# Moving high parts ahead of a normalised block, and moments behind an addition, in stage 4 of a graph kernel

## The chip, the cores and the metric

The kernel runs on one core of one Trainium2 chip. The metric is the device time of one execution in microseconds (us). The kernel before takes 534.47 us, the median of 3 runs (533.65 to 534.49).

The names of the engines in the profile are PE (TensorE), DVE (VectorE), ACT (ScalarE), POOL (GpSimd) and SP (the queue that issues most transfers).

## The reference

The inputs are `x` (2048 x 512) and `adj` (2048 x 2048, mostly zeros, a positive diagonal), both float32, and the small parameters of a quantised layer.

```python
# layer 0: quantised graph convolution, residual, layer norm
support   = relu(quant(x) @ quant(weight))          # 2048 x 512
support_q = quant(support)
x1 = layernorm(x + adj @ support_q)

# layer 1: normalised adjacency applied twice, residual, layer norm
A    = (adj + adj.T) * 0.5 + I
dinv = rowsum(A) ** -0.5                            # 0 where the sum is 0
B    = dinv[:, None] * A * dinv[None, :]
y    = (adj @ B) @ x1                               # called as Coefficient2=adj, A=adj
out  = layernorm(x1 + y)
```

## The kernel before

All five engines run one program each, written out by hand; semaphores join them, and nothing is reordered: an engine that waits for one instruction holds everything that stands behind it.

The 2048 rows are 16 blocks of 128. Every large product is made from 16-bit halves: a value is split into a high part (float16) and a low part (what the high part leaves), and the products of the parts are added up in PSUM. TensorE's stages are:

1. `support = x @ weight` (line 1020).
2. Turning `adj` over, into `at_hi` and `at_lo` (line 1037).
3. `adj @ support_q` (line 1064): block `m` of 16 gives row block `m` of layer 0. The last four blocks, m = 12 to 15, are PE's last work ahead of stage 4.
4. `u = B @ x1` (line 1135, `times_z`): 32 pairs `n`. A pair is two row blocks of `adj` by a quarter of its columns (`G = n // 8`, `p = n % 8`). PE does 24 matmuls in a pair, 12 for each half, and starts a half when its low part is there (`b_done`).
5. `y = adj @ u` (line 1157), 816 matmuls, and then the last layer norm.

What stage 4 needs from the other engines for pair `n`:

- SP loads `adj`'s pair into `sa[n % 2]` (`load_pair`, line 281). It waits for the low parts of pair n - 2, which free that buffer.
- DVE's `add(n)`: two instructions over 1024 columns (lines 782 and 786) add the transposed high and low part to `sa`; some pairs also have a diagonal to add (line 794).
- ACT's `b_high(n)`: two instructions (line 530), one for each half, make the high parts in `bb[n % 2]`. They wait for `add(n)` and for PE to have used the half of pair n - 2 (`b_used`).
- DVE's `b_low(n)`: two instructions (line 802) make the low parts from `sa` and the high parts.

The last four blocks of layer 0, m = 12 to 15, are finished in the same stretch (`J` is 4, `NZD` is 12):

- DVE's `moments(m)`: residual sum (line 770), statistics (773), mean and variance (775). The sum goes into one of two buffers `ts`, so it waits until ACT has read block m - 2 (`zh_done`).
- POOL's `rstd(m)`: three instructions on one column (lines 401, 404 and 406).
- ACT's `x1_out(m)`: the normalised block in float32 (line 497) and its high part (line 509). It waits for `rstd(m)`.
- POOL's `z_low(m)`: the low part of the block (line 414), and then `store(m)` (line 418). POOL does them before `rstd(m + 1)`, in the order written.

The last blocks' high and low parts go to `z` and are the second operand of PE's pairs 6 and 7. Pairs from 8 on also wait for the PSUM banks that `moments(12)` to `moments(15)` read.

Of the kernel before, what the change touches and what calls it, by code (L numbers as in the profile page):

```python
# [26 lines left out]
def build(nc, x, adj, sf, weight, wgt_alpha, act_alpha, act_alpha2, out):  # L27
# [3 lines left out]
    J = 4  # L31
# [4 lines left out]
    NZD = NB - J  # L36
# [13 lines left out]
    with ExitStack() as ctx:  # L50
# [178 lines left out]
        def y_bank(b):  # L229
            return TB + b if b < J else b % J  # L230
# [207 lines left out]
        def _(act):  # L438
# [61 lines left out]
            def x1_out(m):  # L500

                normalise(m)
                i = m % 2
                if m >= NZD:
                    for j in range(J):
                        act.wait_ge(tr_lo[NS - 1, j], 16)
                elif m >= 2:
                    act.wait_ge(st_z[i], 16 * (m // 2))
                nc.scalar.activation(z_home(m)[:, 0, :], ts[:, i, :], ACT.Identity, scale=rv[:, i, 1:2],
                                     bias=rv[:, i, 2:3]).then_inc(zh_done, 1)  # L510

            def b_high(n):

                act.wait_ge(dg_done, 1)
                if n < 2:
                    for i in range(2):
                        act.wait_ge(st_z[i], 16 * (NZD // 2))
                if n % H // 2 == n // H:
                    act.wait_ge(diag, 4 * (n // H) + 2 * (n % 2) + 2)
                else:  # L520
                    act.wait_ge(add2, n + 1)
                for kk in range(2):
                    if n >= 2:
                        g, last = (n - 2) // H, (n - 2) % H == H - 1 and kk == 1
                        if last:
                            act.wait_ge(u_ready, J * (g + 1))
                        else:
                            act.wait_ge(b_used, 2 * (n - 2) + kk + 1 - g)
                    k = 2 * (n % H) + kk
                    nc.scalar.activation(bb[:, n % 2, 0, kk, :], sa[:, n % 2, kk, :], ACT.Copy,  # L530
                                         scale=dk[:, k:k + 1]).then_inc(bh_done, 1)

            def u_high(i):

                act.wait_ge(u_ready, i + 1)
                nc.scalar.activation(u_home(i)[:, 0, :], ps[:, u_bank(i), :], ACT.Copy,
                                     scale=eu[:, i:i + 1]).then_inc(uh_done, 1)
# [70 lines left out]
            b_high(0)  # L608
            b_high(1)
            for n in range(2, NP):  # L610
                if n < 2 + J:
                    x1_out(NZD + n - 2)
                b_high(n)
                G, p = n // H, n % H
                if G > 0 and 1 <= p < 1 + J:
                    u_high(J * (G - 1) + p - 1)
# [8 lines left out]
        def _(dve):  # L625
# [17 lines left out]
            def clip_x(b, blocks):  # L643

                for g, (first, _) in enumerate(LOADS):
                    if first == b:
                        dve.wait_ge(ld_x[g], 16)
                v = xr[:, b:b + blocks, :]
                nc.vector.tensor_scalar(v, v, pinv[:, ALPHA_A:ALPHA_A + 1], 1.0, ALU.mult,
                                        ALU.min).then_inc(x_clip, blocks)  # L650
# [103 lines left out]
            def moments(m):  # L754

                i = m % 2
                dve.wait_ge(ld_xe[i], 16 * (m // 2) + 16)
                if m < NB:
                    if m % J == 0:
                        dve.wait_ge(ct_done, 2 * (m // J) + 2)  # L760
                    if m >= 2:
                        dve.wait_ge(zh_done, m - 1)
                    dve.wait_ge(x2_ready, m + 1)
                    src, scale, freed, count = ps[:, m % J, :], c2[:, m // J:m // J + 1], x2_free, m + 1
                else:
                    b = m - NB
                    dve.wait_ge(ln_out, m - 1)
                    dve.wait_ge(x5_ready, b + 1)
                    src, scale, freed, count = ps[:, y_bank(b), :], c4[:, b // J:b // J + 1], x5_free, b + 1
                nc.vector.scalar_tensor_tensor(out=ts[:, i, :], in0=src, scalar=scale, in1=xe[:, i, :],  # L770
                                               op0=ALU.mult, op1=ALU.add).then_inc(freed, 1)
                dve.wait_ge(freed, count)
                nc.vector.bn_stats(bst[:, 0:6], ts[:, i, :]).then_inc(bs_done, 1)
                dve.wait_ge(bs_done, m + 1)
                nc.vector.bn_aggr(mv[:, i, :], bst[:, 0:6]).then_inc(mv_done, 1)  # L775

            def add(n):

                G, p = n // H, n % H
                dve.wait_ge(ld_sa[n % 2], 16 * (n // 2) + 16)  # L780
                v = sa[:, n % 2, :, :]
                nc.vector.scalar_tensor_tensor(out=v, in0=at_hi[:, 2 * p:2 * p + 2, G * F:(G + 1) * F],  # L782
                                               scalar=inv_a[:, G:G + 1], in1=v,
                                               op0=ALU.mult, op1=ALU.add).then_inc(add1, 1)
                dve.wait_ge(add1, n + 1)
                nc.vector.scalar_tensor_tensor(out=v, in0=at_lo[:, 2 * p:2 * p + 2, G * F:(G + 1) * F],  # L786
                                               scalar=inv_a[:, G:G + 1], in1=v,
                                               op0=ALU.mult, op1=ALU.add).then_inc(add2, 1)
                if p // 2 == G:
                    dve.wait_ge(add2, n + 1)  # L790
                    for kk in range(2):
                        c = (2 * p + kk - J * G) * P
                        d = sa[:, n % 2, kk, c:c + P]
                        nc.vector.scalar_tensor_tensor(out=d, in0=ident[:, :], scalar=2.0, in1=d, op0=ALU.mult,
                                                       op1=ALU.add).then_inc(diag, 1)

            def b_low(n):

                for kk in range(2):
                    k = 2 * (n % H) + kk  # L800
                    dve.wait_ge(bh_done, 2 * n + kk + 1)
                    nc.vector.scalar_tensor_tensor(out=bb[:, n % 2, 1, kk, :], in0=sa[:, n % 2, kk, :],  # L802
                                                   scalar=dk[:, k:k + 1], in1=bb[:, n % 2, 0, kk, :], op0=ALU.mult,
                                                   op1=ALU.subtract).then_inc(b_done, 1)

            def u_low(i):

                dve.wait_ge(uh_done, i + 1)
                nc.vector.scalar_tensor_tensor(out=u_home(i)[:, 1, :], in0=ps[:, u_bank(i), :], scalar=eu[:, i:i + 1],
                                               in1=u_home(i)[:, 0, :], op0=ALU.mult,  # L810
                                               op1=ALU.subtract).then_inc(u_free, 1)
# [123 lines left out]
            b_low(1)  # L935
            for n in range(2, NP):
                G, p = n // H, n % H
                if n < 2 + J:
                    moments(NZD + n - 2)
                add(n)  # L940
                if G > 0 and 2 <= p < 2 + J:
                    u_low(J * (G - 1) + p - 2)
                b_low(n)
# [257 lines left out]
```

## Time and profile before

| | before |
|---|---|
| median of 3 runs | 534.47 us |
| the profiled execution's own time | 533.89 us |
| its span | 532.0 us |
| PE busy | 517.0 us (97%) |
| PE weight loads busy | 268.7 us (50%) |
| DVE busy | 320.5 us (60%) |
| ACT busy | 189.1 us (36%) |
| POOL busy | 102.2 us (19%) |
| mean granted TensorE clock | 0.996 of full |

The span is the stretch from the first to the last instruction; the execution's own time is 1.89 us longer. The end of a matmul is modelled: one is given as 0.38 us long, though the next starts 0.216 us after it, so where PE waits is read from the gaps between its groups, not from the share of busy time. The page's chain that ended last is PE for 58% of the span: 31% in stage 5 (line 1157) and 26% in stage 4 (line 1135).

### The profile page before, as it was taken

What the parts mean: (1) busy time and instruction counts of PE and PEld (TensorE: products, weight loads), DVE (VectorE), ACT (ScalarE), POOL (GpSimd) and SP (SyncE); (2) the same over time, 40 slices, a digit from 0 to 9 for tenths busy, and PEclk for the clock granted to TensorE, in tenths of its full rate; (3) what the DMA queues carried; (4) which work ended last, traced back from release to release, by engine and by line L of the source; (5) the groups of instructions that cost most, each with busy time, mean ns of one, the idle gap of its engine ahead of it and who ended that gap; (6) DMA issues with size and microseconds to landing.
All of it is one profiled execution on the core that took longest, in us unless ns stands there. A gap on an engine that the chain in (4) does not pass through costs nothing.

```text
span 532.0 us, 6706 instructions
## 1 busy us (share of the span) xinstructions
PE 517.0 (97%) x2586; PEld 268.7 (50%) x2586; DVE 320.5 (60%) x482; ACT 189.1 (36%) x345; POOL 102.2 (19%) x185
## 2 busy tenths in 40 slices
PE   7999999999999997899999999999999999999996
PEld 6688656555554443344444444444444444444444
DVE  5897788987797885789989878842031211121122
ACT  3688767888462324323333324311011010000000
POOL 2554000544245545300000000000011010010001
PEclk9999999999999999899999999999999999999999
DMA  8900545739499661332333232303022112112111
GB/s 299 400 13 1 192 164 172 285 127 288 179 208 281 244 217 62 117 119 81 117 118 104 95 117 82 119 1 118 1 79 80 39 51 69 41 39 79 40 41 39
DMA packets 35688, 65.45 MB, mean 123 GB/s; under 512 B 11080, under 2 KB 11336, under 8 KB 35528
## 3 DMA queue, kind: packets, MB, share of 16 engines
q1 hardware_dynamic: 33264, 57.55, 33.5%
q0 software_dynamic: 2240, 7.34, 3.6%
q8 instruction: 20, 0.33, 0.3%
q10 hardware_dynamic: 152, 0.13, 0.1%
q14 instruction: 12, 0.10, 0.1%
HBM read 50.33 MB, written 11.53 MB: 116 GB/s over the span
## 4 chain that ended last, share of the span: by engine, by line
PE 58%; DVE 0%; ACT 0%; POOLq 0%; DVEq 0%; issue 0%; POOL 0%
PE ps L1157 31%; PE ps L1135 26%; DVE bb L802 0%; ACT bb L530 0%; POOLq L50 0%; DVE x1t L964 0%; DVE lnb L954 0%; DVEq L50 0%; DVE bst L957 0%; DVE mv L959 0%; POOL rv L433 0%
## 5 line engine op out<-in xcount | busy, mean ns | idle before, releaser
L1135 PE MATMUL ps<-nat,bb 128*128 128x512 f16 x768 | 168.0, 382 | 5.2 <-DVE bb L802 5.2
L1135 PEld LDWEIGHTS ps<-nat,bb 128*128 128x128 f16 x768 | 75.4, 98 | 97.7 <-DVE bb L802 6.2
L770 DVE SCALAR_TENSOR_TENSOR lnb<-ps,c,lnb 128x512 f32<-128x512 f32 x31 | 23.2, 747 | 130.5 <-PE ps L1157 130.2
L1064 PE MATMUL ps<-q_u,at_hi 128*128 128x512 f16 x256 | 97.0, 379 | 0.0
L1064 PE MATMUL ps<-q_u,at_lo 128*128 128x512 f16 x256 | 97.0, 379 | 0.0
L497 ACT ACTIVATE x1t<-lnb,rv 128x512 f32<-128x512 f32 x31 | 25.2, 812 | 188.9 <-POOL rv L406 188.9
L530 ACT ACTIVATE bb<-sa,dk 128x512 f16<-128x512 f32 x64 | 43.7, 715 | 96.6 <-DVE sa L786 44.2
L1157 PE MATMUL ps<-q_u,at_hi 128*128 128x512 f16 (+2 forms) x272 | 76.7, 366 | 0.0
L1157 PE MATMUL ps<-nat,at_hi 128*128 128x512 f16 (+2 forms) x272 | 76.7, 366 | 0.0
L802 DVE SCALAR_TENSOR_TENSOR bb<-sa,dk,bb 128x512 f16<-128x512 f32 x64 | 47.9, 777 | 27.5 <-ACT bb L530 27.2
L399 POOL TENSOR_TENSOR rv<-mv,cst 128x1 f32<-128x1 f32 x15 | 2.9, 191 | 280.8 <-DVE mv L775 280.8
L1157 PE MATMUL ps<-q_u,at_lo 128*128 128x512 f16 (+2 forms) x136 | 49.5, 366 | 0.0
L1157 PE MATMUL ps<-nat,at_lo 128*128 128x512 f16 (+2 forms) x136 | 49.5, 366 | 0.0
L731 DVE SCALAR_TENSOR_TENSOR at_lo<-ps,s_a,at_hi 128x512 f16<-128x512 f32 x56 | 39.3, 745 | 10.5 <-ACT at_hi L474 10.5
L474 ACT ACTIVATE at_hi<-ps,s_a 128x512 f16<-128x512 f32 x56 | 37.9, 684 | 18.6 <-PE ps L1037 10.4
L782 DVE SCALAR_TENSOR_TENSOR sa<-at_hi,inv_a,sa 128x1024 f32<-128x1024 f16 x32 | 40.8, 1276 | 3.6 <-DMA sa<-in_adj_dram 3.6
L786 DVE SCALAR_TENSOR_TENSOR sa<-at_lo,inv_a,sa 128x1024 f32<-128x1024 f16 x32 | 41.9, 1310 | 1.1
L1157 PEld LDWEIGHTS ps<-q_u,at_hi 128*128 128x128 f16 x272 | 26.3, 98 | 29.6
L1157 PEld LDWEIGHTS ps<-nat,at_hi 128*128 128x128 f16 x272 | 26.3, 98 | 29.3
L699 DVE TENSOR_REDUCE rmax<-nat 128x1 f32<-128x1024 f32 x32 | 37.5, 1209 | 1.7 <-DMA nat<-in_adj_dram 1.6
L1064 PEld LDWEIGHTS ps<-q_u,at_lo 128*128 128x128 f16 x256 | 25.1, 98 | 26.4
L1064 PEld LDWEIGHTS ps<-q_u,at_hi 128*128 128x128 f16 x256 | 25.1, 98 | 25.9
(111 smaller groups left out, 485.9 us busy)
## 6 DMA issues: line engine op xcount, KB each, us to landing
nat<-in_adj_dram SPq DMA_DIRECT2D x32, 512.0 KB, 7.8
sa<-in_adj_dram SPq DMA_DIRECT2D x32, 512.0 KB, 3.6
lnb<-in_x_dram SPq DMA_DIRECT2D x16, 256.0 KB, 3.7
x_scratch<-x1t POOLq DMA_DIRECT2D x16, 256.0 KB, 3.8
lnb<-x_scratch SPq DMA_DIRECT2D x16, 256.0 KB, 2.7
out_dram<-x1t SPq DMA_DIRECT2D x15, 256.0 KB, 2.0
at_hi<-in_x_dram SPq DMA_DIRECT2D x3, 1024.0 KB, 13.0
z_scratch<-bb POOLq DMA_DIRECT2D x12, 256.0 KB, 4.5
```

Source lines behind the costliest of these rows:

```text
L474: nc.scalar.activation(at_hi[:, k, S * F:(S + 1) * F], ps[:, TB + k % 4, :], ACT.Copy, scale=s_a[:, S:S + 1], accum_out=colsum[:, k, S:S + ...
L497: nc.scalar.activation(x1t[:, i, :], ts[:, i, :], ACT.Identity, scale=rv[:, i, 1:2], bias=rv[:, i, 2:3]).then_inc(ln_out, 1)
L530: nc.scalar.activation(bb[:, n % 2, 0, kk, :], sa[:, n % 2, kk, :], ACT.Copy, scale=dk[:, k:k + 1]).then_inc(bh_done, 1)
L699: nc.vector.tensor_reduce(rmax[:, h * J + j:h * J + j + 1], nat[:, j, h * (N // 2):(h + 1) * (N // 2)], AX.X, ALU.max, apply_absolute_valu ...
L731: nc.vector.scalar_tensor_tensor(out=at_lo[:, k, S * F:(S + 1) * F], in0=ps[:, TB + k % 4, :], scalar=s_a[:, S:S + 1], in1=at_hi[:, k, S * ...
L770: nc.vector.scalar_tensor_tensor(out=ts[:, i, :], in0=src, scalar=scale, in1=xe[:, i, :], op0=ALU.mult, op1=ALU.add).then_inc(freed, 1)
L782: nc.vector.scalar_tensor_tensor(out=v, in0=at_hi[:, 2 * p:2 * p + 2, G * F:(G + 1) * F], scalar=inv_a[:, G:G + 1], in1=v, op0=ALU.mult, o ...
L786: nc.vector.scalar_tensor_tensor(out=v, in0=at_lo[:, 2 * p:2 * p + 2, G * F:(G + 1) * F], scalar=inv_a[:, G:G + 1], in1=v, op0=ALU.mult, o ...
L802: nc.vector.scalar_tensor_tensor(out=bb[:, n % 2, 1, kk, :], in0=sa[:, n % 2, kk, :], scalar=dk[:, k:k + 1], in1=bb[:, n % 2, 0, kk, :], o ...
L1064: mm = nc.tensor.matmul(ps[:, m % J, :], a[:, k, m * P:(m + 1) * P], q_sb[:, k, :], start=(k == 0 and a is at_hi), stop=(k == NB - 1 and a ...
L1135: mm = nc.tensor.matmul(ps[:, u_bank(i), :], bb[:, n % 2, a, kk, j * P:(j + 1) * P], z[:, k, t, :], start=(k == 0 and a + t == 0), stop=(k ...
L1157: mm = nc.tensor.matmul(out, a[:, k, b * P:(b + 1) * P], u[:, t, c], start=(k == order[0] and a is at_hi and t == 0), stop=(k == order[-1] ...
```

## The change

For the pairs 2 to 5 alone, ACT makes `b_high(n)` ahead of `x1_out(12 + n - 2)` instead of behind it. On DVE, `moments` of the blocks 13, 14 and 15 stand one place earlier: between `add(n)` and `b_low(n)` of the pairs 2, 3 and 4, where before they stood behind `b_low(n)`. `moments(12)` stays ahead of `add(2)`. No instruction is added or taken out, and PE, POOL and SP have the same instructions in the same order.

```diff
@@ block.scalar
             b_high(0)
             b_high(1)
             for n in range(2, NP):
+                b_high(n)
                 if n < 2 + J:
                     x1_out(NZD + n - 2)
-                b_high(n)
                 G, p = n // H, n % H
                 if G > 0 and 1 <= p < 1 + J:
                     u_high(J * (G - 1) + p - 1)
@@ block.vector
             b_low(1)
             for n in range(2, NP):
                 G, p = n // H, n % H
-                if n < 2 + J:
-                    moments(NZD + n - 2)
+                if n == 2:
+                    moments(NZD)
                 add(n)
+                if n < 1 + J:
+                    moments(NZD + n - 1)
                 if G > 0 and 2 <= p < 2 + J:
                     u_low(J * (G - 1) + p - 2)
                 b_low(n)
```

DVE's program before, from the low parts of pairs 0 and 1 to the addition of pair 3. L770, L773 and L775 are `moments`, L782 and L786 `add`, L802 `b_low`; the tile `lnb` holds `ts`.

```order
L802 SCALAR_TENSOR_TENSOR bb<-sa,dk,bb 128x512 x4
L770 SCALAR_TENSOR_TENSOR lnb<-ps,c,lnb 128x512
L773 BN_STATS bst<-lnb 128x6
L775 BN_AGGR mv<-bst 128x2
L782 SCALAR_TENSOR_TENSOR sa<-at_hi,inv_a,sa 128x1024
L786 SCALAR_TENSOR_TENSOR sa<-at_lo,inv_a,sa 128x1024
L802 SCALAR_TENSOR_TENSOR bb<-sa,dk,bb 128x512 x2
L770 SCALAR_TENSOR_TENSOR lnb<-ps,c,lnb 128x512
L773 BN_STATS bst<-lnb 128x6
L775 BN_AGGR mv<-bst 128x2
L782 SCALAR_TENSOR_TENSOR sa<-at_hi,inv_a,sa 128x1024
L786 SCALAR_TENSOR_TENSOR sa<-at_lo,inv_a,sa 128x1024
```

DVE's program in the change, from the same place to the addition of pair 3.

```order
L802 SCALAR_TENSOR_TENSOR bb<-sa,dk,bb 128x512 x4
L770 SCALAR_TENSOR_TENSOR lnb<-ps,c,lnb 128x512
L773 BN_STATS bst<-lnb 128x6
L775 BN_AGGR mv<-bst 128x2
L782 SCALAR_TENSOR_TENSOR sa<-at_hi,inv_a,sa 128x1024
L786 SCALAR_TENSOR_TENSOR sa<-at_lo,inv_a,sa 128x1024
L770 SCALAR_TENSOR_TENSOR lnb<-ps,c,lnb 128x512
L773 BN_STATS bst<-lnb 128x6
L775 BN_AGGR mv<-bst 128x2
L802 SCALAR_TENSOR_TENSOR bb<-sa,dk,bb 128x512 x2
L782 SCALAR_TENSOR_TENSOR sa<-at_hi,inv_a,sa 128x1024
L786 SCALAR_TENSOR_TENSOR sa<-at_lo,inv_a,sa 128x1024
```

The low parts of pair 2 stand behind the moments of block 13 now; the pairs 3 and 4 have it the same way, and pair 5 has no moments near it.

ACT's program before, from the high parts of pairs 0 and 1 (L530) to those of pair 3. L497 and L509 are `x1_out`.

```order
L530 ACTIVATE bb<-sa,dk 128x512 x4
L497 ACTIVATE x1t<-lnb,rv 128x512
L509 ACTIVATE nat<-lnb,rv 128x512
L530 ACTIVATE bb<-sa,dk 128x512 x2
L497 ACTIVATE x1t<-lnb,rv 128x512
L509 ACTIVATE nat<-lnb,rv 128x512
L530 ACTIVATE bb<-sa,dk 128x512 x2
```

ACT's program in the change, from the high parts of pairs 0, 1 and 2 to those of pair 4.

```order
L530 ACTIVATE bb<-sa,dk 128x512 x6
L497 ACTIVATE x1t<-lnb,rv 128x512
L509 ACTIVATE nat<-lnb,rv 128x512
L530 ACTIVATE bb<-sa,dk 128x512 x2
L497 ACTIVATE x1t<-lnb,rv 128x512
L509 ACTIVATE nat<-lnb,rv 128x512
L530 ACTIVATE bb<-sa,dk 128x512 x2
```

Each pair's high parts have come one normalised block forward: those of pair 3 stand behind block 12 and not behind block 13, and those of pair 6 are now the first behind block 15, where before those of pair 5 were.

## Rows read from the trace of the kernel before

**Rows 1.** The chain that ended last: start, length, what.

```profile
221.22 140.03 PE ps L1135 x648
```

**Rows 2.** Timeline of PE, stage 4's start: start, length, what, count, [idle before <-releaser].

```profile
188.07 20.88 PE L1135 MATMUL ps<-nat,bb 128*128 128x512 f16 x96
212.27 7.04 PE L1135 MATMUL ps<-nat,bb 128*128 128x512 f16 x24 [3.31 <-DVE bb L802]
221.22 29.09 PE L1135 MATMUL ps<-nat,bb 128*128 128x512 f16 x134 [1.91 <-DVE bb L802]
```

**Rows 3.** PE by stretches: stretch, us, busy (x count), granted clock, DMA share, GB/s.

```profile
188.07:208.95 20.88, 20.88 (x97) 1.00 0.48 159
212.27:219.31 7.04, 7.04 (x24) 0.76 0.34 112
```

**Rows 4.** Timeline of ACT, pairs 2, 3 and 6.

```profile
193.45 0.72 ACT L530 ACTIVATE bb<-sa,dk 128x512 f16<-128x512 f32 x1 [0.66 <-PE ps L1135]
...
199.89 0.81 ACT L497 ACTIVATE x1t<-lnb,rv 128x512 f32<-128x512 f32 x1 [5.72 <-POOL rv L406]
...
201.32 1.32 ACT L530 ACTIVATE bb<-sa,dk 128x512 f16<-128x512 f32 x2
...
224.43 1.33 ACT L530 ACTIVATE bb<-sa,dk 128x512 f16<-128x512 f32 x2 [3.89 <-issue]
```

**Rows 5.** Timeline of DVE, pairs 2 and 3, and the low parts of pairs 6 and 7.

```profile
190.53 1.28 DVE L786 SCALAR_TENSOR_TENSOR sa<-at_lo,inv_a,sa 128x1024 f32<-128x1024 f16 x1
...
194.21 0.75 DVE L802 SCALAR_TENSOR_TENSOR bb<-sa,dk,bb 128x512 f16<-128x512 f32 x1 [0.17 <-ACT bb L530]
194.88 0.74 DVE L770 SCALAR_TENSOR_TENSOR lnb<-ps,c,lnb 128x512 f32<-128x512 f32 x1
...
196.49 1.25 DVE L782 SCALAR_TENSOR_TENSOR sa<-at_hi,inv_a,sa 128x1024 f32<-128x1024 f16 x1
197.78 1.29 DVE L786 SCALAR_TENSOR_TENSOR sa<-at_lo,inv_a,sa 128x1024 f32<-128x1024 f16 x1
202.05 1.87 DVE L802 SCALAR_TENSOR_TENSOR bb<-sa,dk,bb 128x512 f16<-128x512 f32 x2 [2.99 <-ACT bb L530]
...
225.18 1.42 DVE L802 SCALAR_TENSOR_TENSOR bb<-sa,dk,bb 128x512 f16<-128x512 f32 x2 [0.84 <-ACT bb L530]
...
229.95 1.42 DVE L802 SCALAR_TENSOR_TENSOR bb<-sa,dk,bb 128x512 f16<-128x512 f32 x2 [0.84 <-ACT bb L530]
```

**Rows 6.** Timeline of POOL in stage 4.

```profile
201.56 1.16 POOL L414 TENSOR_TENSOR nat<-x1t,nat 128x512 f16<-128x512 f32 x1 [1.70 <-ACT nat L509]
...
205.63 1.12 POOL L401 TENSOR_SCALAR rv<-mv 128x1 f32<-128x1 f32 x1 [2.35 <-DVE mv L775]
206.83 1.61 POOL L404 TENSOR_TENSOR rv<-rv,nhalf 128x1 f32<-128x1 f32 x1
...
210.51 1.16 POOL L414 TENSOR_TENSOR nat<-x1t,nat 128x512 f16<-128x512 f32 x1 [1.70 <-ACT nat L509]
```

**Rows 7.** Timeline of POOL in stage 3, one turn of the same ring.

```profile
157.82 1.16 POOL L414 TENSOR_TENSOR bb<-x1t,bb 128x512 f16<-128x512 f32 x1 [1.70 <-ACT bb L509]
...
160.43 0.56 POOL L404 TENSOR_TENSOR rv<-rv,nhalf 128x1 f32<-128x1 f32 x1
...
163.06 1.16 POOL L414 TENSOR_TENSOR bb<-x1t,bb 128x512 f16<-128x512 f32 x1 [1.70 <-ACT bb L509]
```

**Rows 8.** Timeline of DVE in stage 3, beside POOL's L414.

```profile
157.35 0.74 DVE L770 SCALAR_TENSOR_TENSOR lnb<-ps,c,lnb 128x512 f32<-128x512 f32 x1
...
163.21 2.09 DVE L786 SCALAR_TENSOR_TENSOR sa<-at_lo,inv_a,sa 128x1024 f32<-128x1024 f16 x1
```

**Rows 9.** Timeline of SP: the issue of x's block 13 and of pair 3.

```profile
170.71 0.61 SPq L262 DMA_DIRECT2D lnb<-in_x_dram  x1
...
189.06 0.43 SPq L281 DMA_DIRECT2D sa<-in_adj_dram  x1
```

**Rows 10.** Line 281 (pair loads) from 180 to 215 us: landing.

```profile
DMA to landing us min/median/max: 3.6/4.1/5.2
```

## The prediction

> **What bounds the kernel now.** I read the chain that ended last first, to see from when on PE alone sets the end. It is PE without a break from 221.22 us, for the 648 matmuls that are left of stage 4 and then for stage 5 [rows 1]. So whatever makes PE finish stage 4 earlier is gained one for one, and nothing done on another engine after 221.22 us can shorten the kernel.
>
> Second, PE's timeline just ahead of that point. Stage 4 begins at 188.07 us and its first four pairs, 96 matmuls, run through in 20.88 us. Then PE waits 3.31 us, does pair 4 in 7.04 us, and waits 1.91 us for pair 5; both waits are for DVE's low parts, line 802 [rows 2]. Third, the granted clock of these stretches: 1.00 in the first four pairs, 0.76 in pair 4, which explains why its 24 matmuls take 7.04 us [rows 3].
>
> The steady pace is 140.03 / 648 = 0.2161 us a matmul [rows 1], 5.19 us a pair. All 768 matmuls at this pace take 165.96 us, so stage 4 would end at 188.07 + 165.96 = 354.03 us, against 221.22 + 140.03 = 361.25 us. **7.22 us is all that can be won here**: 3.31 and 1.91 us of waiting, 7.04 - 5.19 = 1.85 us of slow clock, and 0.15 us of small change.
>
> Fourth, who is late, on ACT and DVE. DVE has pair 3's addition done at 197.78 + 1.29 = 199.07 us, and then waits 2.99 us for ACT's high parts [rows 5]. ACT has waited 5.72 us for POOL's line 406 and does block 13 (from 199.89 us) before those high parts (201.32 us) [rows 4]. POOL in turn waited 2.35 us for DVE's moments [rows 6]. It is a circle: moments, rstd on POOL, normalised block, high parts, low parts, next moments. It goes round once in 210.51 - 201.56 = 8.95 us [rows 6], while PE uses up a pair in 5.19 us. PE's lead over it lasts four pairs.
>
> **The change, part by part.** It cuts the circle in two places: the high parts of pair n no longer wait for the block beside it, and the moments no longer wait for the low parts. What is left are two chains, and I follow both against the times at which PE wants a pair when it never stops: 188.07 + 5.19 n, that is 203.6, 208.8, 214.0, 219.2 and 224.4 us for pairs 3 to 7.
>
> *Pair 2.* The addition ends at 190.53 + 1.28 = 191.81 us [rows 5]. Moments of block 13 now follow at once; they take 194.88 to 196.49, 1.61 us [rows 5], and end at 193.4. Their input was issued at 170.71 us [rows 9], twenty microseconds before, so no wait is added there. ACT's second high part still waits for PE to leave pair 0, to 193.45 us, and ends at 194.17 [rows 4]. So the moments lie wholly in time in which DVE waited anyway, and pair 2's low parts end at 194.21 + 0.75 = 194.96 us as before [rows 5]. Cost nothing.
>
> *DVE's chain from there.* An addition takes 199.07 - 196.49 = 2.58 us. Pairs 3 and 4 have moments between, 1.61 us, in which ACT makes the high parts (1.32 us for both [rows 4]), so DVE no longer waits for them. Pairs 5 to 7 have no moments, and wait 0.84 us as pairs 6 and 7 do now [rows 5]. Low parts take 4.77 (229.95 - 225.18) - 0.84 - 2.58 = 1.35 us, the first half ready 0.75 us after the start [rows 5]. And each pair from 3 to 6 meets one of POOL's `z_low`, which now falls into an addition. What that costs the DVE instruction beside it lies between nothing (line 770 ran beside POOL's line 414 at 157.82 us and took its usual 0.74 us, but it has PSUM as one input) and the whole 1.16 us of line 414 [rows 5 to 8]. For the addition itself there is a row: 2.09 us beside line 414 at 163.06, against 1.28 us alone, 0.81 us more [rows 5, 7, 8]; I take 0.81.
>
> First half of the low parts ready, wanted:
> pair 3: 194.9 + 2.6 + 0.8 + 1.6 + 0.75 = 200.7, wanted 203.6
> pair 4: 201.3 + 3.4 + 1.6 + 0.75 = 207.1, wanted 208.8
> pair 5: 207.7 + 3.4 + 0.84 + 0.75 = 212.7, wanted 214.0
> pair 6: 213.3 + 3.4 + 0.84 + 0.75 = 218.3, wanted 219.2
> pair 7: 218.9 + 2.6 + 0.84 + 0.75 = 223.1, wanted 224.4
>
> Every pair is in time, the tightest by 0.9 us. With 1.16 us for each of the four meetings pair 6 comes 1.4 us later, at 219.7, half a microsecond late; with nothing it is 4 us early. After that DVE needs 4.77 us for a pair against 5.19, as it does today from 221 us on with less lead (225.18 + 0.75 against a start of pair 6 at 226.4), and PE does not wait there.
>
> *The ACT and POOL chain.* `b_high(n+1)` still stands behind `x1_out(12 + n - 2)`, so the blocks must not come too slowly. Block 12 now runs behind pair 2's high parts: it ends at 194.17 + 1.43 = 195.6 us (1.43 is 201.32 - 199.89 [rows 4]), about 3.5 us later than before, and POOL's `z_low(12)`, store and `rstd(13)` are all queued behind it. One turn of this ring (z_low, store, rstd, x1_out) takes 163.06 - 157.82 = 5.24 us in stage 3, with one store more in it [rows 7]. In stage 4 it takes 8.95 - 2.35 = 6.60 us once the wait for moments is out [rows 6]; that wait goes, since moments come earlier now. The difference is POOL's own operations, 1.61 us for a power that took 0.56 [rows 6, 7]. I take 6.6. Block 15 is then out at 195.6 + 3 x 6.6 = 215.4 us, and pair 6's first low part 0.72 + 0.75 us later, 216.9 us, before the 219.2 at which it is wanted. Upper end: `z_low` itself held by one more addition instruction, 6.6 + 1.29 = 7.9 us, gives 219.3 + 1.5 = 220.8 us, 1.6 us late.
>
> The Trainium skill (SBUF — State Buffer, "Who interferes with whom") says that a VectorE instruction with two SBUF inputs and a GpSimd instruction that reads SBUF lock each other out for a whole instruction, whichever started first. The trace agrees in both directions (1.61 for 0.56 us on POOL, 2.09 for 1.28 us on DVE). It speaks against this change, since it puts additions and low parts of several pairs back to back beside POOL; its extreme is the last rival.
>
> *Transfers.* SP's queue is not reordered. A pair's load is issued when the low parts of the pair two before are done, and lands 3.6 to 5.2 us later [rows 10]. Pair 3 is issued at 189.06 us [rows 9] and there by 194.3 at the latest; it is wanted at 194.9. Pairs 4, 5 and 6, from the table: 195.0, 201.3 and 207.7 plus 5.2, wanted 201.3, 207.7, 213.3. Hidden, by 0.4 us at the least. The blocks' parts for PE's pairs 6 and 7 are ready one `z_low` after block 15, about 217 us, and the last is wanted in pair 7.
>
> **Sum.** Both waits go, and with them the slow clock behind the first: -7.22 us. The profiled execution took 533.89 us, so 526.7 us; the median of the runs shown is 534.47, 0.6 us above it, so 527.2 us for the median.
>
> **Rivals.**
> (a) *A short wait is left at pair 6.* The ring takes 7.9 us, or DVE is held for longer or more often than in the table. Price 1.6 us; the wait of 1.91 us before was followed by full clock, 24 matmuls further on nothing is slow [rows 1, 2], so there is no clock loss: 534.47 - 5.6 = 528.9 us. For it: only 0.9 us of spare on DVE's chain. Against: it needs every meeting at its worst.
> (b) *The slow clock comes anyway.* Then only 3.31 + 1.91 + 0.15 = 5.4 us are won: 529.1 us. For it: only that one phase at 0.76 is seen in the stage. Against: it begins right behind the longest wait [rows 2, 3]. The Trainium skill (TensorE: Matmul & The Clock Gate, Part 1) has the clock halved by idleness, and by that it goes with the wait.
> (c) *The circle is not cut.* POOL still turns in 8.95 us because moments come no earlier in effect: block 15 at 222.5, pair 6 at 223.9, a wait of 4.7 us, and 1.85 us of slow clock behind it. 0.7 us are left, 533.8 us, no measurable change. Against: moments no longer have low parts ahead of them.
> (d) *Slower: POOL is locked out.* Each of the four operations of a turn is held by a whole DVE instruction: 5.24 + 4 x 1.29 = 10.4 us a turn. Block 15 is out at 226.8, pair 6 starts at 228.3, a wait of 9.1 us, plus 1.85 us of slow clock, less the 7.22 us: 3.7 us slower, 538.2 us. It decides from 9.2 us a turn on, where the wait and the slow clock eat up the 7.22 us. For it: the lock is in the rows, and ACT's queue now puts pairs 3 to 6 behind the blocks 12 to 15. Against: the moments and waits of DVE, 1.6 and 0.84 us in each pair, leave POOL free.
>
> **How the numbers follow.** Forecast 0.73 (own range 526.3 to 528.0), (a) 0.13, (b) 0.04, (c) 0.05, (d) 0.05. A difference of 0.2%, 1.1 us, is what can be told from none here. Faster is forecast, (a) and (b): 0.90. Same is (c): 0.05. Slower is (d): 0.05. The range goes from 526.3 (the lowest run, 533.65, less 7.22, rounded down) to 529.8, above (a) and (b), and leaves out (c) and (d).
>
> **What would show it.** PE in stage 4 as one piece from 188 us, 768 matmuls in about 166 us, the granted clock at 1.00 throughout, and the chain that ended last PE alone from stage 3 on. DVE's line 802 without waits of 2.99 us, 0.84 at most. POOL's line 414 at a pitch of 5.2 to 6.6 us. Some line 782 or 786 of about 2.1 us. I am wrong if PE waits for line 802 at pair 5 or 6 for over 1 us, if the pitch on POOL is 8 us or more, or if a pair's load ends a wait of line 782.

## The result: 7.9 us faster, with the profile of the changed kernel

| | before | with the change |
|---|---|---|
| median | 534.08 us (4 runs, 533.65 to 534.49) | 526.20 us (4 runs, 525.81 to 526.41) |
| the profiled execution's own time | 533.89 us | 526.41 us |
| its span | 532.0 us | 524.6 us |
| PE busy | 517.0 us | 515.8 us |
| mean granted TensorE clock | 0.996 | 0.998 |

The ratio is 0.9852, with a 95% interval of 0.9835 to 0.9869. Five more runs of the change gave a median of 526.22 us. The forecast said 527.2 us and a range of 526.3 to 529.8 us, so the time fell 0.1 us below the range. That miss is smaller than the noise: the interval of the ratio is 525.3 to 527.1 us on this base. The gain was 7.9 us against the 7.22 forecast.

The chain that ended last, in the profile of the change (start, length, what):

```profile
188.05 165.76 PE ps L1137 x768
353.81 165.89 PE ps L1159 x816
```

The timeline of PE there has the same stage as one piece:

```profile
187.89 165.92 PE L1137 MATMUL ps<-nat,bb 128*128 128x512 f16 x768
```

The two waits of [rows 2] are gone, and stage 5 starts at 353.81 us instead of 361.25: 7.44 us earlier. Stage 4 itself began 0.18 us earlier (187.89 against 188.07) and is 7.26 us shorter (165.92 against 173.18). Behind it both profiles have the same 170.8 us. So of the 7.44 us between these two profiles, 7.26 lie in the stretch that the prediction named; the 0.18 us of an earlier start come from ahead of it, where the two kernels have the same program.

DVE in the change (start, length, engine, line, tiles, count, [idle before <-releaser]):

```profile
193.30 1.47 DVE L802 SCALAR_TENSOR_TENSOR bb<-sa,dk,bb 128x512 f16<-128x512 f32 x2
194.69 1.28 DVE L782 SCALAR_TENSOR_TENSOR sa<-at_hi,inv_a,sa 128x1024 f32<-128x1024 f16 x1
196.00 2.06 DVE L786 SCALAR_TENSOR_TENSOR sa<-at_lo,inv_a,sa 128x1024 f32<-128x1024 f16 x1
197.99 0.74 DVE L770 SCALAR_TENSOR_TENSOR lnb<-ps,c,lnb 128x512 f32<-128x512 f32 x1
...
199.59 1.38 DVE L802 SCALAR_TENSOR_TENSOR bb<-sa,dk,bb 128x512 f16<-128x512 f32 x2
200.89 1.28 DVE L782 SCALAR_TENSOR_TENSOR sa<-at_hi,inv_a,sa 128x1024 f32<-128x1024 f16 x1
202.20 2.06 DVE L786 SCALAR_TENSOR_TENSOR sa<-at_lo,inv_a,sa 128x1024 f32<-128x1024 f16 x1
...
205.79 1.38 DVE L802 SCALAR_TENSOR_TENSOR bb<-sa,dk,bb 128x512 f16<-128x512 f32 x2
...
211.29 1.43 DVE L802 SCALAR_TENSOR_TENSOR bb<-sa,dk,bb 128x512 f16<-128x512 f32 x2 [0.84 <-ACT bb L530]
...
216.85 1.42 DVE L802 SCALAR_TENSOR_TENSOR bb<-sa,dk,bb 128x512 f16<-128x512 f32 x2 [0.84 <-ACT bb L530]
```

The wait of 2.99 us for the high parts in [rows 5] is nowhere; for pairs 3 and 4 line 802 follows the moments without a wait. Line 786 takes 2.06 us in four pairs, 3 to 6, each time beside POOL's line 414 (`z_low`).

POOL in the change: `z_low` of block 13 beside the addition of pair 4, what follows it, and `z_low` of block 14 beside the addition of pair 5:

```profile
201.04 2.14 POOL L414 TENSOR_TENSOR nat<-x1t,nat 128x512 f16<-128x512 f32 x1 [1.91 <-ACT nat L509]
...
203.83 0.48 POOL L401 TENSOR_SCALAR rv<-mv 128x1 f32<-128x1 f32 x1
204.39 0.56 POOL L404 TENSOR_TENSOR rv<-rv,nhalf 128x1 f32<-128x1 f32 x1
...
207.24 2.14 POOL L414 TENSOR_TENSOR nat<-x1t,nat 128x512 f16<-128x512 f32 x1 [1.91 <-ACT nat L509]
```

A turn now takes 207.24 - 201.04 = 6.20 us against 8.95 [rows 6], and POOL no longer waits for moments ahead of line 401. The power on line 404 is back at 0.56 us from 1.61 [rows 6], since it now falls beside moments and not beside an addition. Instead `z_low` takes 2.14 us in two of the four blocks, 1.43 and 1.50 in the others, where it took 1.16.

The rows show how both come to be late. `z_low` starts at 201.04 us, inside line 782 (200.89 to 202.17), and ends at 203.18, 1.01 us after line 782 does. Line 786 starts at 202.20 and ends at 204.26, 1.08 us after `z_low` does. It looks like a queue of three: the subtraction behind the first addition, the second addition behind the subtraction. The other three meetings, from 195.55, 207.24 and 213.43 us, have the same two distances within 0.02 us.

ACT in the change, pair 4's high parts and block 14 behind them:

```profile
204.34 1.33 ACT L530 ACTIVATE bb<-sa,dk 128x512 f16<-128x512 f32 x2 [3.45 <-DVE sa L786]
205.58 0.80 ACT L497 ACTIVATE x1t<-lnb,rv 128x512 f32<-128x512 f32 x1
```

The high parts wait for the addition alone now, and the block starts behind them without a wait of its own.

### The profile page after: what moved, and what is told of

Same layout as the page of the kernel before. It is cut to its first block, busy times and chain, and to the rows that moved or that the text cites. A ratio compares the mean times of both kernels' runs of the same rounds, so it can differ in the third digit from the quotient of the medians.

```text
span 524.6 us, 6706 instructions
## 1 busy us (share of the span) xinstructions
PE 515.8 (98%) x2586; PEld 269.5 (51%) x2586; DVE 321.7 (61%) x482; ACT 189.4 (36%) x345; POOL 100.2 (19%) x185
## 4 chain that ended last, share of the span: by engine, by line
PE 93%; ACT 2%; DVE 2%; POOL 1%; issue 1%; POOLq 0%; DVEq 0%; ACTq 0%
PE ps L1159 32%; PE ps L1137 32%; PE ps L1066 18%; PE ps L1022 5%; PE ps L1039 4%; PE ps L976 1%; PE ps L1005 1%; ACT dump L466 1%; ACT at_hi L474 1%; ACT bb L509 0%; DVE at_lo L694 0%; DVE at_lo L689 0%; POOL bb L414 0%; ACT x1t L497 0%; DVE at_lo L731 0%
## 5 line engine op out<-in xcount | busy, mean ns | idle before, releaser
L1137 PE MATMUL ps<-nat,bb 128*128 128x512 f16 x768 | 165.9, 379 | 0.0
L770 DVE SCALAR_TENSOR_TENSOR lnb<-ps,c,lnb 128x512 f32<-128x512 f32 x31 | 23.2, 747 | 130.9 <-PE ps L1159 130.3
L497 ACT ACTIVATE x1t<-lnb,rv 128x512 f32<-128x512 f32 x31 | 25.1, 810 | 165.4 <-POOL rv L406 165.4
L530 ACT ACTIVATE bb<-sa,dk 128x512 f16<-128x512 f32 x64 | 44.0, 717 | 112.3 <-DVE sa L786 68.9
L802 DVE SCALAR_TENSOR_TENSOR bb<-sa,dk,bb 128x512 f16<-128x512 f32 x64 | 46.2, 748 | 19.3 <-ACT bb L530 19.2
L731 DVE SCALAR_TENSOR_TENSOR at_lo<-ps,s_a,at_hi 128x512 f16<-128x512 f32 x56 | 39.3, 744 | 10.5 <-ACT at_hi L474 10.5
L786 DVE SCALAR_TENSOR_TENSOR sa<-at_lo,inv_a,sa 128x1024 f32<-128x1024 f16 x32 | 44.2, 1382 | 1.1
L474 ACT ACTIVATE at_hi<-ps,s_a 128x512 f16<-128x512 f32 x56 | 37.9, 684 | 18.2 <-PE ps L1039 10.4
L782 DVE SCALAR_TENSOR_TENSOR sa<-at_hi,inv_a,sa 128x1024 f32<-128x1024 f16 x32 | 40.9, 1279 | 2.8 <-DMA sa<-in_adj_dram 2.8
```

The lines of the kernel that those rows point to most:

```text
L474: nc.scalar.activation(at_hi[:, k, S * F:(S + 1) * F], ps[:, TB + k % 4, :], ACT.Copy, scale=s_a[:, S:S + 1], accum_out=colsum[:, k, S:S + ...
L497: nc.scalar.activation(x1t[:, i, :], ts[:, i, :], ACT.Identity, scale=rv[:, i, 1:2], bias=rv[:, i, 2:3]).then_inc(ln_out, 1)
L731: nc.vector.scalar_tensor_tensor(out=at_lo[:, k, S * F:(S + 1) * F], in0=ps[:, TB + k % 4, :], scalar=s_a[:, S:S + 1], in1=at_hi[:, k, S * ...
L1137: mm = nc.tensor.matmul(ps[:, u_bank(i), :], bb[:, n % 2, a, kk, j * P:(j + 1) * P], z[:, k, t, :], start=(k == 0 and a + t == 0), stop=(k ...
```

## The experiments

### Each half of the change by itself

ScalarE's half alone, against the kernel before:

```diff
             for n in range(2, NP):
+                b_high(n)
                 if n < 2 + J:
                     x1_out(NZD + n - 2)
-                b_high(n)
```

> ScalarE's half of the change alone: the high parts of pairs 2 to 5 stand ahead of the normalised block, while VectorE keeps the order of before (moments, addition, low parts). Theory 1 (two chains; VectorE's is the tight one): with the moments ahead of the addition, their 1.6 us no longer cover the high parts, so each of pairs 3 to 5 costs VectorE 1.6 + 2.6 + 0.8 (held by GpSimd) + 0.84 + 1.35 = 7.2 us against TensorE's 5.19. Pair 5's first low part then comes at about 216.0 us, 2 us late: one wait of about 2 us, 2.0 to 2.8 us more than the whole change, 528.2 to 529.0 us, no slow clock. Rival (only taking the high parts out of the circle matters): the full gain, within 0.3 us of the whole change. Rival (both halves are needed to cut the circle): most of the 7.4 us stays, 532 us or more.

Measured: 526.58 us, ratio 0.9852 (0.9829 to 0.9874). PE in stage 4:

```profile
187.66 31.29 PE L1135 MATMUL ps<-nat,bb 128*128 128x512 f16 x144
219.14 134.85 PE L1135 MATMUL ps<-nat,bb 128*128 128x512 f16 x624 [0.19 <-DVE bb L802]
```

DVE of the same run, one pair (pair 4):

```profile
201.05 0.75 DVE L770 SCALAR_TENSOR_TENSOR lnb<-ps,c,lnb 128x512 f32<-128x512 f32 x1
...
202.66 1.44 DVE L782 SCALAR_TENSOR_TENSOR sa<-at_hi,inv_a,sa 128x1024 f32<-128x1024 f16 x1
204.13 1.28 DVE L786 SCALAR_TENSOR_TENSOR sa<-at_lo,inv_a,sa 128x1024 f32<-128x1024 f16 x1
206.26 1.41 DVE L802 SCALAR_TENSOR_TENSOR bb<-sa,dk,bb 128x512 f16<-128x512 f32 x2 [0.84 <-ACT bb L530]
207.59 0.74 DVE L770 SCALAR_TENSOR_TENSOR lnb<-ps,c,lnb 128x512 f32<-128x512 f32 x1
```

My first theory expected a wait of 2 us at pair 5 and 528.2 to 529.0 us; there is one of 0.19 us at pair 6. The first rival, the full gain, comes nearer: the median is 0.4 us above the whole change's, and stage 4 is 166.33 us long (187.66 to 353.99), 0.41 more than with the whole change, so in the profile the difference is that one wait. A pair takes 207.59 - 201.05 = 6.54 us and not 7.2. The missing 0.6 us is the term for POOL: in this order `z_low` falls beside the statistics and the additions are only 0.16 us longer (1.44), not 0.8. Pair 5's low part is ready at 213.54 us and wanted at 213.6, so the half just suffices; pair 6's comes at 219.08 us and is wanted at 218.8.

VectorE's half alone:

```diff
             for n in range(2, NP):
                 G, p = n // H, n % H
-                if n < 2 + J:
-                    moments(NZD + n - 2)
+                if n == 2:
+                    moments(NZD)
                 add(n)
+                if n < 1 + J:
+                    moments(NZD + n - 1)
```

> VectorE's half alone: moments of blocks 13 to 15 stand between addition and low parts, while ScalarE keeps the normalised block ahead of the high parts. Theory 1: block 12 runs early as before (ends near 192.2 us), rstd of block 13 is free to start then because its moments end at 193.4, so GpSimd's turn is about 6.6 us instead of 8.95 and all low parts come before TensorE wants them (pair 5 near 212 against 214.0). Then this half alone gives the full gain: within 0.3 us of the whole change, no wait of TensorE in stage 4. Rival (both halves are needed): the high parts still stand behind the normalised block, so TensorE waits, 528 us or more. Rival (GpSimd held by VectorE more than now): a wait at pair 4 or 5 of 1 to 3 us.

Measured: 526.72 us, ratio 0.9856 (0.9831 to 0.9881). PE runs through stage 4 without a wait:

```profile
187.42 165.92 PE L1137 MATMUL ps<-nat,bb 128*128 128x512 f16 x768
```

ACT of the same run, the blocks 13, 14 and 15:

```profile
195.68 0.82 ACT L497 ACTIVATE x1t<-lnb,rv 128x512 f32<-128x512 f32 x1 [2.15 <-POOL rv L406]
...
202.42 0.82 ACT L497 ACTIVATE x1t<-lnb,rv 128x512 f32<-128x512 f32 x1 [3.72 <-POOL rv L406]
...
209.14 0.81 ACT L497 ACTIVATE x1t<-lnb,rv 128x512 f32<-128x512 f32 x1 [3.98 <-POOL rv L406]
```

The theory's path held: 6.7 us a turn (6.74 and 6.72), where the forecast was 6.6, and no wait. Its "within 0.3 us of the whole change" did not: the medians are 0.5 us apart, though stage 4 is 165.92 us long in both profiles. This 0.5 us is inside the intervals, and one of the four executions, at 528.11 us, stands apart from the rest.

So the circle needs to be cut in one place only, and here either will do. The two halves don't add up; together they only leave more room.

### The change and the kernel before once more

> The change once more, to have its size with a narrow interval beside its halves. Theory 1 (the gain is the two waits and the slow clock, 7.2 to 7.5 us, and the rest of the 7.9 between the medians is scatter): a ratio of 0.9855 to 0.9867, that is 7.1 to 7.8 us. Rival (something beyond TensorE's waits got faster): 7.9 us or more again, and a stretch of the profile outside stage 4 that is shorter.

Measured: 526.22 us, ratio 0.9845 (0.9823 to 0.9868), against 534.67 us for the kernel before (17 runs): 8.45 us between the medians. Its profile has stage 4 in 165.92 us again. So the first theory's 7.1 to 7.8 us were too few, but its rival isn't right either: no stretch outside stage 4 got shorter. The kernel before is what moved. Its spans went from 531.3 to 534.3 us among these runs, those of the change from 524.0 to 524.7. I profiled it three more times.

> The kernel before once more, as a kernel of its own, for a second profile of it. Its four times so far lie in two places, 533.65 and 534.49 us. Theory 1 (scatter of the stretch ahead of stage 4, 0.2 us between the two profiles, and of the slow clock phase behind the first wait): the same two waits of about 3.3 and 1.9 us for the low parts of pairs 4 and 5, ratio 1.000 within 0.001; the start of stage 4 moves by 0.1 to 0.4 us. Rival: the length of the slow clock phase differs between executions, by some tenths of a us in pair 4.

> The kernel before once more, for a further profile. Two profiles of it show 532.0 and 531.7 us, at the low end of its spans (530.9 to 534.3). Theory 1 (a turn of the circle takes longer in some executions): in a slower execution pair 5's low part comes later than 221.2 us, and stage 5 as much later. Theory 2 (the slow clock reaches into pair 5 or later, where no wait hides it): pair 5's low part comes at 221 us in every profile, and its 24 matmuls take more than 5.2 us in a slower one.

> The same again, for a fourth profile of the kernel before; the theories are those of the run before it.

PE in stage 4 of the first of them (span 531.7 us):

```profile
187.02 15.70 PE L1135 MATMUL ps<-nat,bb 128*128 128x512 f16 x72
202.97 5.35 PE L1135 MATMUL ps<-nat,bb 128*128 128x512 f16 x24 [0.24 <-DVE bb L802]
211.91 8.00 PE L1135 MATMUL ps<-nat,bb 128*128 128x512 f16 x24 [3.60 <-DVE bb L802]
220.87 140.03 PE L1135 MATMUL ps<-nat,bb 128*128 128x512 f16 x648 [0.96 <-DVE bb L802]
```

of the second (span 532.6 us):

```profile
187.32 15.70 PE L1135 MATMUL ps<-nat,bb 128*128 128x512 f16 x72
203.84 5.35 PE L1135 MATMUL ps<-nat,bb 128*128 128x512 f16 x24 [0.82 <-DVE bb L802]
212.79 7.04 PE L1135 MATMUL ps<-nat,bb 128*128 128x512 f16 x24 [3.60 <-DVE bb L802]
221.74 140.03 PE L1135 MATMUL ps<-nat,bb 128*128 128x512 f16 x648 [1.91 <-DVE bb L802]
```

of the third (span 533.4 us):

```profile
187.51 20.88 PE L1135 MATMUL ps<-nat,bb 128*128 128x512 f16 x96
211.99 6.78 PE L1135 MATMUL ps<-nat,bb 128*128 128x512 f16 x24 [3.59 <-DVE bb L802]
220.93 141.72 PE L1135 MATMUL ps<-nat,bb 128*128 128x512 f16 x648 [2.17 <-DVE bb L802]
```

The third by stretches (us, busy, granted clock, DMA):

```profile
220.93:227.00 6.07, 6.07 (x21) 0.72 0.41 130
227.00:362.65 135.65, 135.65 (x630) 1.00 0.30 93
```

For the first of these profiles the ratio held (0.9995), but stage 4 began 1.05 us earlier than in the profile of [rows 2], not 0.1 to 0.4, there is a short wait at pair 3 as well, and the slow phase in pair 4 is 0.96 us longer, as the rival had it.

Of the two theories about the scatter, neither holds as it was written. A turn of the circle never takes longer: it is 8.95 or 8.96 us in all four profiles. But pair 5 does begin later in one of them, 221.74 us. And the slow clock does reach into pair 5 in another. Two things move:

- *The slow clock can come twice.* In the third of these profiles the clock falls behind the second wait too, to 0.72 over the next 6 us, and nothing waits behind it that could hide it: 141.72 - 140.03 = 1.69 us lost. In the profile that the prediction rests on it stayed at full speed there.
- *PE and DVE start apart by more or less.* PE begins stage 4 between 187.02 and 188.07 us, and the low parts of pair 5 are there between 220.9 and 221.7. The wait is the difference between the two. In the second of these profiles PE begins at 187.32 us and pair 5 at 221.74, so PE loses 221.74 - 187.32 - 5 x 5.19 = 8.47 us; in the profile of [rows 2] it is 7.2. DVE was late there before stage 4 had begun: its low parts of pair 0 start at 184.73 us, against 183.89 to 184.12 in the other three.

What stage 4 took beyond the 165.92 us of the change: 7.26 us in the profile of [rows 2], then 7.96 (360.90 - 187.02 - 165.92), 8.53 (361.77 - 187.32 - 165.92) and 9.22 us (362.65 - 187.51 - 165.92). The mean is 8.2 us. The difference of the medians, 7.9 us at first and 8.45 with more runs, is near this mean and not at the 7.3 of the first profile. That profile has the latest start of stage 4 of all fourteen profiles of this document, whose starts run from 187.02 to 188.07 us, and so the smallest lateness of DVE against PE.

The first of the three says something more. Pair 4 took 8.00 us there and not 7.04, and yet pair 5 began no later: the wait ahead of it was 0.96 us instead of 1.91. At full clock the 24 matmuls of a pair are shown as 5.35 us when a wait stands on both sides (pair 3 of the same profile). So slow clock plus wait are 2.65 + 0.96 = 3.61 us here, and 1.69 + 1.91 = 3.60 us in [rows 2].

### One wait of a chosen length

These are the changed kernel with extra work on VectorE ahead of pair 5's low parts, so that PE waits once and nothing circles. The extra results go to an unused place. The run with seven is shown; the others have 5 or 10 in its place.

```diff
+                if n == 5:
+                    dve.wait_ge(add2, n + 1)
+                    for e in range(7):
+                        nc.vector.bn_stats(dump[:, 512 + 24 * e:536 + 24 * e].bitcast(F32), sa[:, 1, 0, :])
                 b_low(n)
```

> The change, with seven extra statistics instructions (0.69 us each, results not used) on VectorE between pair 5's addition and its low parts. They move pair 5's first low part from 212.0 to about 216.3 us, so that TensorE waits once, about 2.5 us from 213.8 us on, with no circle behind it. Theory 1 (a wait of about 2 us is followed by full clock, as the 1.91 us one was; scatter of the kernel before comes from its circle of ScalarE, GpSimd and VectorE): 2.5 us slower than the change, times within 1 us of each other. Theory 2 (the granted clock falls behind such a wait too, and how long it stays down differs from one execution to the next): 1 to 3 us more than that, and times scattered over 2 us or more, as before's are (spans 530.9 to 534.3 against 524.0 to 524.7 with the change).

> The kernel with seven extra instructions and one wait of 2.40 us once more. Its six spans fell into two groups, 525.7 to 526.4 and 528.3 to 528.7 us, and the one profiled (528.3) shows the clock at half behind the wait. Theory (whether a wait of about 2 us brings the slow clock is decided anew in each execution, and it costs 1.7 to 2.8 us where it does): two groups again, about 2 us apart. If the profiled execution is of the lower group (span near 526), its 648 matmuls from pair 5 on take 140.0 us instead of 141.72. Rival (the groups have another cause): the two groups show the same 141.7 us in stage 4.

> The same with five extra instructions: 1.2 us less on VectorE, so one wait of about 1.2 us ahead of pair 5. Theory: a wait this short brings the slow clock seldom or never (none was seen behind 0.82, 0.96 and 1.22 us): about 1.2 us slower than the change, spans near 525.5 us, within 1 us of each other. Rival: groups 2 us apart here too.

> The same with ten extra instructions: one wait of about 4.7 us ahead of pair 5. Theory 1: the wait is longer than the 3.31 us one, so the clock falls, and here no second wait hides the slow phase: 4.7 + 1.9 to 2.8 us (pair 4 took 7.04 in one profile of the kernel before and 8.00 us in the other, against 5.19), 6.6 to 7.5 us slower than the change. If the slow phase is what scatters, the times here scatter over 1 us or more, and fewer where they agree. Rival: no loss beyond the wait, 4.7 us.

| extra instructions | PE waits | spans, us | median, us |
|---|---|---|---|
| 5 | 1.24 us | 525.8, 525.8, 526.3, 526.6, 526.9 | 528.15 |
| 7 | 2.40 us | 525.7, 525.9, 526.0, 526.4 and 528.3, 528.7 | 527.95 |
| 7, again | 2.38 us | 526.3, 526.6, 526.9 and 528.9, 529.0, 529.6 | 529.69 |
| 10 | 4.42 us | 529.3 to 530.5 | 531.50 |

PE with seven extra instructions, the first time:

```profile
215.82 141.72 PE L1141 MATMUL ps<-nat,bb 128*128 128x512 f16 x648 [2.40 <-DVE bb L802]
```

and the second time:

```profile
215.48 140.03 PE L1141 MATMUL ps<-nat,bb 128*128 128x512 f16 x648 [2.38 <-DVE bb L802]
```

The granted clock behind the wait, first and second time:

```profile
216.00:218.00 2.00, 2.00 (x6) 0.54 0.51 164
```

```profile
216.00:218.00 2.00, 2.00 (x11) 1.00 0.43 140
```

The same kernel with the same wait ran the matmuls behind it at half clock once and at full clock once. The two differ by 1.69 us, the same 1.69 us as in the kernel before. The spans fall into two groups, 2 us apart, both times. With 1.24 us of waiting there is one group, with 4.42 us also, and its profile has the slow clock:

```profile
218.00 141.72 PE L1141 MATMUL ps<-nat,bb 128*128 128x512 f16 x648 [4.42 <-DVE bb L802]
```

The executions that were not profiled agree. In the group of shorter spans the mean granted clock is 0.998 to 1.000, in the group of longer ones 0.995 or 0.996, both times; with five extra instructions it is 0.998 or 0.999 in all five executions, with ten 0.995 or 0.996 in all six.

So theory 2 of the first run holds as to the scatter (527.49 to 530.56 us), and whether the slow clock comes is settled anew in each execution. A wait of about 2 us costs itself plus nothing or plus 1.7 us. The last wait of the kernel before is of this kind; its 3.3 to 3.6 us ahead of pair 4 brought the slow clock in all four profiles. What it is in an execution that decides between the two, no run here shows.

The expectation for the slow phase behind a single wait, 1.9 to 2.8 us, was too high: 1.69 us. The extra instructions also took 0.60 us each and not 0.69 (ten in 6.03 us), so the waits are a little short of what I had planned. With ten the median is 5.3 us above the change's and not 6.6 to 7.5; the profiled execution, the slowest of the six, has 6.28 us of it in stage 4, 4.42 us of wait and 1.69 us of slow clock among them.

With five extra instructions the median is 1.9 us above the change's, and the profiled execution (span 525.8 us) has 1.4 us of it in stage 4, 187.64 to 354.97 us against 165.92 us. The other 0.5 us, in executions that were not profiled, I can't place; the median of the kernel before itself lies anywhere from 533.8 to 535.0 us between the sets of runs of this document, and that of the change was not taken again beside these.

### More work on GpSimd

The change again, with more low parts on GpSimd. The run with two extra ones is shown (`extra` is a semaphore of its own, declared above); the other has 4 in both places.

```diff
+                if m >= NZD:
+                    for e in range(2):
+                        nc.gpsimd.tensor_tensor(zm[:, 1, :], x1t[:, m % 2, :], zm[:, 0, :],
+                                                ALU.subtract).then_inc(extra, 1)
+                        pool.wait_ge(extra, 2 * (m - NZD) + e + 1)
                 nc.gpsimd.tensor_tensor(zm[:, 1, :], x1t[:, m % 2, :], zm[:, 0, :], ALU.subtract).then_inc(zl_done, 1)
```

> The change, with GpSimd doing the low part of each of the blocks 12 to 15 three times over instead of once, same values. A turn of GpSimd's ring (low part, store, rstd, normalised block) is 5.8 us of work in the profile of the change; two more low parts make it 8.2 us (1.16 us each) or up to 9.9 (2.14 each, held by VectorE). Theory 1 (the high parts of pair 6 stand behind block 15, and 7.4 us a turn is the limit): block 15 out at 195.4 + 3 x 8.2 = 220.0 us, pair 6's low part 1.5 us later, a wait of 2.4 us at pair 6, 528.5 to 531 us. Rival (block 15 has more spare than that): within 0.5 us of the change.

Measured: 535.18 us, ratio 1.0023 (1.0010 to 1.0036). ACT, the blocks 13 to 15:

```profile
204.09 0.82 ACT L503 ACTIVATE x1t<-lnb,rv 128x512 f32<-128x512 f32 x1 [4.73 <-POOL rv L407]
...
213.60 0.81 ACT L503 ACTIVATE x1t<-lnb,rv 128x512 f32<-128x512 f32 x1 [6.76 <-POOL rv L407]
...
222.76 0.81 ACT L503 ACTIVATE x1t<-lnb,rv 128x512 f32<-128x512 f32 x1 [6.42 <-POOL rv L407]
```

PE of the same run:

```profile
217.02 7.04 PE L1143 MATMUL ps<-nat,bb 128*128 128x512 f16 x24 [2.91 <-DVE bb L808]
226.19 5.35 PE L1143 MATMUL ps<-nat,bb 128*128 128x512 f16 x24 [2.12 <-DVE bb L808]
232.76 129.67 PE L1143 MATMUL ps<-nat,bb 128*128 128x512 f16 x600 [1.22 <-DVE bb L808]
```

The turns of the ring are 10.5 us (block 12's line 503 starts at 193.63), 9.5 and 9.2, above the 8.2 that I worked out. In the same profile the three low parts of a block take 3.9 to 4.9 us on POOL instead of 3.5, and a pair's low parts on DVE up to 2.95 us instead of 1.38: each engine takes longer beside the other. The time agrees with the turning point of the prediction's last rival, 9.2 us a turn: at 9.7 us on average the change is worth nothing, and is 0.2% slower. But the waits are spread over pairs 4 (0.25 us), 5, 6 and 7, not one wait at pair 6, and stage 4 is 8.9 us longer than with the change. The expected 528.5 to 531 us was missed by 4 us.

> The same with four extra low parts for each block: 5.8 + 4.6 = 10.4 us a turn, up to 12.5. Theory 1: past the 9.2 us a turn from which the changed order is slower than the order before: pair 6's low part at 195.4 + 31.2 + 1.5 = 228.1 us or later, a wait of 9 us, slow clock behind it, 11 us slower than the change and 3 us slower than before, 536 to 540 us. Rival: the ring is not what pair 6 waits for, under 530 us.

Measured: 543.64 us, ratio 1.0175 (1.0155 to 1.0195), slower than before as theory 1 has it, but by 9.8 us between the medians (533.85 before) and not by 3. The turns are 13.1, 11.5 and 12.0 us, around the upper end of 12.5 and not at the 10.4 that the forecast was worked out from. PE waits three times, and each wait is followed by a slow phase, of 1.69, 1.69 and 2.7 us (624 matmuls at full clock take 134.85):

```profile
211.40 7.04 PE L1143 MATMUL ps<-nat,bb 128*128 128x512 f16 x24 [2.89 <-DVE bb L808]
221.61 7.04 PE L1143 MATMUL ps<-nat,bb 128*128 128x512 f16 x24 [3.17 <-DVE bb L808]
233.62 137.53 PE L1143 MATMUL ps<-nat,bb 128*128 128x512 f16 x624 [4.97 <-DVE bb L808]
```

## Why the prediction was right in its mechanism and short in its size

**Right: what bounds, and both chains.** The waits were those of line 802, they are gone, and nothing took their place. The table of pairs against the profile, first half of the low parts ready:

| pair | forecast | measured | wanted (187.89 + 5.19 n) |
|---|---|---|---|
| 3 | 200.7 | 200.34 | 203.5 |
| 4 | 207.1 | 206.54 | 208.7 |
| 5 | 212.7 | 212.04 | 213.8 |
| 6 | 218.3 | 217.60 | 219.0 |

The term for `z_low`, 0.8 us in each of the pairs 3 to 6, was 2.06 - 1.28 = 0.78 us in each. The table is 0.4 to 0.7 us late: 0.2 us is the start (pair 3's addition at 194.69, not 194.9), and an addition with its hold took 197.99 - 194.69 = 3.30 us, not 3.4. Both columns show one thing more: DVE is still slower than PE, 6.2 us for a pair with moments and 5.5 us for pairs 5 and 6, against 5.19. PE's lead over it shrinks from 3.1 us at pair 3 to 1.4 at pair 6 and only grows again behind it. The change doesn't make the chain faster than PE; it makes the lead last for the four blocks.

The ring of POOL turned in 6.2 us against 6.6. That is not POOL's own pace but DVE's: POOL waited for ACT, and ACT for the additions, 3.45 us ahead of pair 4's high parts. No load ended a wait of line 782 beyond pair 2's, which was there before.

**Wrong: the size.** The step that failed is "7.22 us is all that can be won here", and with it the lower end of the range, "the lowest run less 7.22". It holds for the two profiles compared, 7.26 us in stage 4. But it is a number of one execution. In four profiles the kernel before loses 7.26, 7.96, 8.53 and 9.22 us there, 8.2 on average, for the two reasons above, and the one that I read has the least. The change takes away the scatter with the waits. A range that went down by as much as one more slow phase, 1.7 us, would have held it; I treated the waits as if each execution had the same ones.

Of the 1.05 us between the forecast (527.25 before it was rounded) and 526.20 measured, 0.39 us is the median of three runs, 534.47, against 534.08 with the fourth; 0.66 us is the gain, 7.88 against 7.22. But the base was no mistake: with 17 runs it is 534.67 us, the change is 526.22, and then all of the error, 8.45 against 7.22, is the gain.

**Wrong: the slow clock as a term of its own.** I added 3.31 + 1.91 + 1.85 us. The sum is right, but the last two are not separate: pair 5's start was set by DVE, so a slower pair 4 only shortens the wait behind it (3.61 and 3.60 us together in two profiles). A change that took away the slow clock alone would have won nothing. The term is also too large: it takes 5.19 us, a pace from start to start, from 7.04, which holds the whole length of the last matmul. Like with like it is 7.04 - 5.35 = 1.69 us, and the rest belongs to the "small change". Rival (b), the slow clock without a wait, didn't come: no stretch of stage 4 is below 1.00 with the change. Rival (a) rested on the reading that a wait of 1.91 us is followed by full clock, so that a short wait costs only itself; it held behind 1.91 (twice), 2.12 and 2.38 us and failed behind 2.17 and 2.40.

**Rivals (a), (c) and (d).** None came, though (a) is what ScalarE's half alone shows in small, 0.19 us at pair 6. (a) had 0.9 us of room in the table, 1.4 in the profile. (c), moments not earlier, is refuted by POOL's turn of 6.2 us. (d) needs 9.2 us a turn; the run with two more low parts, at 9.7 us a turn, shows that such a point is real, and the kernel is 3 us a turn away from it. Half of what (d) rests on is there: `z_low` and additions do hold each other, by 0.3 to 1.0 us in a meeting, but not each of POOL's four operations is held.

**Not foreseen: either half is enough.** The prediction argued with both cuts together and never asked what one does. With VectorE's half alone POOL's ring turns in 6.7 us, with ScalarE's half alone DVE has a pair in 6.54 us; both are slower than PE's 5.19, and both are fast enough for PE's lead to last through four blocks, ScalarE's half just so.

## What to carry to other kernels

When several engines (here three: VectorE, GpSimd and ScalarE) hand one thing round in a circle that takes longer than the engine that sets the end needs for it, look for one place to cut it: put the part that the next round needs ahead of the part that only has to be done some time. One cut was worth as much here as two, within 0.5 us. Then ask how many rounds there are: a chain that is still too slow does no harm if the lead outlasts it. And a wait of the engine that sets the end of the program should be priced from several executions, since the wait is the difference of two chains that shift against each other, and what the clock does behind it may differ.

## What the runs showed of the hardware that I had not expected

- The granted clock behind a wait of TensorE of about 2 us is not the same in each execution. Behind 1.91 us (twice), 2.12 and 2.38 us it stayed at 1.00; behind 2.17 and 2.40 us it fell to its lower level (0.50 in one stretch of 2 us behind the first, 0.54 behind the second: 1.2 GHz of 2.4), which cost 1.69 us. Behind 0.82 to 1.24 us it never fell in the profiles taken. Behind 2.89 us and more it always did, in nine waits, and that cost 1.4 to 2.7 us.
- A GpSimd subtraction over 512 columns that started inside one VectorE addition over 1024 took 2.14 us instead of 1.16 and ended 1.01 us after that addition; the next addition took 2.06 us instead of 1.28 and ended 1.08 us after the subtraction. Where the subtraction fell beside statistics, in the run of ScalarE's half alone, it took 1.16 us and the addition behind them 1.44. Four extra subtractions in a row beside VectorE's work took 5.5 to 6.7 us, 1.4 to 1.7 each.
